# A block of spectral attention and a network of one-bit weights: weight bits in units of one 4 KB line, two buffers for prepared quarters, more units in the own tiles, token sums on GpSimd, another order of the first loads

### Which function is being tuned?

```python
def _layernorm(x, axis=-1, eps=1e-5):
    m = jnp.mean(x, axis=axis, keepdims=True)
    v = jnp.var(x, axis=axis, keepdims=True)
    return (x - m) / jnp.sqrt(v + eps)

def _L0_attn_ref(x, Wk, bk, Wv, bv, Wq, bq):          # x: (4, 8192, 1024)
    k = jnp.fft.fft(x @ Wk.T + bk)
    v = jnp.fft.fft(x @ Wv.T + bv)
    q = jnp.fft.fft(x @ Wq.T + bq)
    kv = jnp.cumsum(k * v, axis=1)
    queried = kv * jnp.conj(q)
    nrm = jnp.sqrt(jnp.sum(jnp.abs(queried) ** 2, axis=-1, keepdims=True))
    queried = queried / (1e-09 + nrm)
    return jnp.real(jnp.fft.ifft(queried)) / np.sqrt(1024).astype(np.float32)

def _L0_ffn_ref(x, k0, k1, k2, s0, s1, s2):           # k0 (2048, 4096), k1 (4096, 4096), k2 (4096, 1024), bool
    conn = lambda kb, x: x @ jnp.where(kb, 1.0, -1.0)
    h = jnp.concatenate([x, -x], axis=-1)
    h = jax.nn.relu(s0 * conn(k0, h)) * 2
    h = jax.nn.relu(s1 * conn(k1, h)) * 2
    return s2 * conn(k2, h)

xn = _layernorm(x)
out = x + _L0_attn_ref(xn, ...) + _L0_ffn_ref(xn, ...)
```

### What was edited?

The host lays the bits of each unit out as one line of 4096 bytes per partition (`kraw`), so that half a unit of layer 0 and a whole one of layers 1 and 2 is one load. The units are cut otherwise, so that one covers 1024 adjoining bytes of every prepared row. Two activations make the four quarters in `wq0` or `wq1`; two of the seven matrices' subtractions are done in place, and the other three results lie in `ws`, which has a store and a semaphore of its own. ScalarE issues the loads of units 9 and up itself. Own tiles 1 and 7 take three units each and tiles 2 to 6 take four (26 in all, 20 before); 12 stay in layer 1 of tile 0 (18 before) and four in layer 0 of tile 1. The network's own units use buffer 0 alone.

The six W loads and their transforms move from the steps 1 to 6 of the other half's LayerNorm into steps 0 to 2, two in each, and the small scale loads go ahead of the cosines. GpSimd adds the 32 blocks of normalized tokens to `xsum` as they come; TensorE then sums over 128 partitions in two matmuls, where it read all 32 blocks in 64.

```diff
@@ -136,9 +138,10 @@
-UNITS = ([(0, kp, mh) for kp in range(2) for mh in range(4)]
-         + [(1, kp, mh) for mh in range(4) for kp in range(8)]
-         + [(2, kp, 0) for kp in range(8)])
+UNITS = ([(0, mh, m) for mh in range(4) for m in range(2)]
+         + [(1, mi, kq) for mi in range(8) for kq in range(4)]
...
@@ -146,24 +149,19 @@
-OWN_UNITS = {t: range(6, 8) if t == 1 else range(8 + 3 * (t - 2), 11 + 3 * (t - 2)) for t in range(1, NST)}
-FFN_UNITS = {(1, 0): (range(26, 31), range(31, 36), range(36, 40), range(40, 44)),
-             (0, 1): (range(44, 45), range(45, 46), range(46, 47), range(47, 48))}
-SPOTS = {(0, 1, p, 3): list(FFN_UNITS[(0, 1)][p]) for p in range(4)}
-for _p, _spots in enumerate(((2, 2, 0, 1), (2, 2, 0, 1), (2, 2, 0, 0), (1, 1, 1, 1))):
-    _u = FFN_UNITS[(1, 0)][_p][0]
+OWN_UNITS, _u = {}, 6
+for _t in range(1, NST):
+    _n = 3 if _t in (1, NST - 1) else 4
+    OWN_UNITS[_t] = range(_u, _u + _n)
+    _u += _n
+SPOTS = {}
+for _l, _p, _spots in ((1, 0, (1, 1, 0, 1)), (1, 1, (1, 1, 0, 1)), (1, 2, (1, 1, 0, 1)), (1, 3, (1, 1, 0, 1)),
+                       (0, 0, (0, 0, 0, 1)), (0, 1, (0, 0, 0, 1)), (0, 2, (0, 0, 0, 1)), (0, 3, (0, 0, 0, 1))):
     for _i, _n in enumerate(_spots):
-        SPOTS[(1, 0, _p, _i)] = list(range(_u, _u + _n))
+        SPOTS[(_l, 1 - _l, _p, _i)] = list(range(_u, _u + _n))
         _u += _n
-BUF = [1 if u in range(27, 40, 2) else 0 for u in range(len(UNITS))]
-RAW_AT = {RING: [27]}
-for (_l, _t, _p, _i), _us in SPOTS.items():
-    _c = CHUNK0[(_l, _t)] + (7 * (_p + 1) + 3 if _l == 0 else 14 * _p + (2, 6, 10, 12)[_i] + 9)
-    for _u in _us:
-        if _u + 2 < len(UNITS):
-            RAW_AT.setdefault(_c, []).append(_u + 2)
+BUF = [u % 2 if u < OWN_UNITS[NST - 1][0] else 0 for u in range(len(UNITS))]
 LATE = ((), (0,), (1,), (2, 3))
...
@@ -197,9 +195,7 @@
             for p in ("k", "v", "q")}
     bvec = {p: nc.dram_tensor("b" + p, [D], F32, kind="ExternalInput")
             for p in ("k", "v", "q")}
-    k0u = nc.dram_tensor("k0u", [2 * D, F0], U8, kind="ExternalInput")
-    k1u = nc.dram_tensor("k1u", [F0, F1], U8, kind="ExternalInput")
...
@@ -331,14 +333,16 @@
                 *[(120 + 16 * i, "A" + p, [128, NDK * D], BF16, 16) for i, p in enumerate("kvq")],
                 *[(168 + 8 * i, f"xn_f{i}", [128, NDK * TST], F16, 8) for i in range(2)],
                 *[(184 + 4 * i, f"raw{i}", [128, 4 * 1024], U8, 4) for i in range(2)],
-                (192, "wp", [128, 7 * 1024], BF16, 14))
+                (192, "wq0", [128, 4 * 1024], BF16, 8),
+                (200, "ws", [128, 3 * 1024], BF16, 6))
...
                 (84, "srow", [1, D], F16, 2), (86, "t16", [1, 512], BF16, 1),
-                (192, "xn_t0", [128, NTC * D], F16, 8))
+                (192, "xn_t0", [128, NTC * D], F16, 8),
+                (200, "xsum", [128, D], F32, 4), (204, "xsum_h", [128, D], F16, 2))
     lc = layout("c",
                 (24, "z0", [128, NMB * D], BF16, 8),
...
@@ -351,7 +355,8 @@
                 (88, "squares", [128, D], BF16, 2),
                 (90, "ones", [128, TST], BF16, 1),
                 (92, "sG", [128, 8 * 512], BF16, 8),
-                (100, "xn_t", [128, NTC * D], F16, 8))
+                (100, "xn_t", [128, NTC * D], F16, 8),
+                (108, "wq1", [128, 4 * 1024], BF16, 8))
...
-    le = layout("e", (32, "wp_r1", [128, 7 * 4096], BF16, 56))
...
@@ -388,8 +391,8 @@
     xt = {p: ld["xt" + p] for p in ("P4", "P5", "P6", "P7")}
     xn_b, xa, part_b = ld["xn_b"], [ld[f"xa{i}"] for i in range(4)], [ld[f"part{i}"] for i in range(4)]
-    wp_all = [la["wp"][:].rearrange("p (r c) -> p r c", r=7),
-              le["wp_r1"][:].rearrange("p (r c) -> p r c", r=7)[:, :, 3072:4096]]
+    wq, ws = [la["wq0"], lc["wq1"]], la["ws"]
+    xsum, xsum_h = lb["xsum"], lb["xsum_h"]
...
-    def units_stored(eng, upto):
+    def quarters_stored(eng, upto):
         for buf in range(2):
             n = sum(1 for u in range(upto) if BUF[u] == buf)
             if n:
-                eng.wait_ge(s_po[buf], 32 * n)
+                eng.wait_ge(s_po[buf], 16 * n)
+    def units_stored(eng, upto):
+        quarters_stored(eng, upto)
+        eng.wait_ge(s_ps, 16 * upto)
...
     def _(sync):
+        for i, x in enumerate((s0r, s1r, s2r, maskr)):
+            sync.dma_start(s_scales[:, i:i + 1], x.ap()).then_inc(s_scal, 16)
         sync.dma_start(trig[:], trigm.ap().rearrange("(k p) m -> p k m", p=128)).then_inc(s_const, 16)
-        for i, s in enumerate((s0r, s1r, s2r, maskr)):
-            sync.dma_start(s_scales[:, i:i + 1], s.ap()).then_inc(s_const, 16)
         sync.dma_start(ident_t[:], identm.ap()).then_inc(s_const, 16)
...
-        def load_unit(u):
-            layer, kp, mh = UNITS[u]
+        def load_first(u):
             for h in range(HALF0[u], HALF0[u + 1]):
                 if h >= 2:
                     sync.wait_ge(s_pa, HALF_UNIT[h - 2] + 1)
-                if layer == 2:
-                    src, rows, cs = k2u, 0, slice(0, 512)
-                else:
-                    src = k1u if layer == 1 else k0u
-                    rows = D * (h - HALF0[u])
-                    cs = slice(mh * 512, (mh + 1) * 512)
-                half_k = F0 // 2 if layer else D // 2
-                for kh in range(2):
-                    r = rows + kh * half_k + kp * 256
-                    sync.dma_start(
-                        raw_t[h % 2][:, kh * 2048:(kh + 1) * 2048],
-                        src.ap()[r:r + 256, :].rearrange("(t p) (h c) -> p h t c", p=128, h=2)
-                        [:, :, :, cs]).then_inc(s_pl[h % 2], 16)
...
-        def transpose_own(t):
+                sync.dma_start(raw_t[h % 2][:], kraw.ap()[h]).then_inc(s_pl[h % 2], 16)
+        def write_own(t):
             sync.wait_ge(s_xn, 4 * (ln_own(t) + 1))
             sync.dma_start(
                 xn_dram.ap()[t * TST:(t + 1) * TST, :].rearrange("(j p) d -> p j d", p=128),
                 own_block(t)[:]).then_inc(s_xnw, 16)
+        def transpose_own(t):
             sync.wait_ge(s_xnw, 16 * (t + 1))
             if t >= 2:
...
-        load_unit(0)
+        load_first(0)
+        write_own(0)
         transpose_own(0)
         store_transposed(0)
-        load_unit(1)
+        load_first(1)
         gram_done(sync)
         sync.dma_start(sG[:], Gm.ap().rearrange("(k p) j -> p k j", p=128)).then_inc(s_sg, 16)
+        write_own(1)
         transpose_own(1)
-        load_unit(2)
+        load_first(2)
         store_transposed(1)
         for u in range(3, 6):
-            load_unit(u)
-        for t in range(1, NST):
-            units = list(OWN_UNITS[t])
-            for u in units[:-1]:
-                load_unit(u)
-            if t + 1 < NST:
-                transpose_own(t + 1)
-            load_unit(units[-1])
-            if t + 1 < NST:
-                store_transposed(t + 1)
-        load_unit(FFN_UNITS[(1, 0)][0][0])
+            load_first(u)
+        for t in range(2, NST):
+            if t == 2:
+                load_first(6)
+            write_own(t)
+            if t == 2:
+                load_first(7)
+            transpose_own(t)
+            if t == 2:
+                load_first(8)
+            store_transposed(t)
         sync.wait_ge(s_xn, 4 * N_LN)
         for layer, t in LAYERS:
             for i in range(CHUNKS[layer]):
                 n = CHUNK0[(layer, t)] + i
-                for u in RAW_AT.get(n, ()):
-                    load_unit(u)
                 if n >= RING:
                     sync.wait_ge(s_step, chunk_used(n - RING))
                 if layer == 0:
...
@@ -490,8 +488,8 @@
                         units_stored(sync, 8)
                     src, size = w0c.ap()[i // 7, PROD_AT[ORDER[i % 7]]], 2048
                 elif layer == 1:
-                    if t == 0 and i % 14 == 0:
-                        units_stored(sync, 16 + 8 * (i // 14))
+                    if t == 0 and i % 14 < 2:
+                        units_stored(sync, 12 + 8 * (i // 14) + 4 * (i % 14))
                     src, size = w1c.ap()[2 * (i // 14) + i % 2, PROD_AT[ORDER[i % 14 // 2]]], 4096
...
@@ -511,7 +509,7 @@
             return singles[n % 4]
-        te.wait_ge(s_const, 16 * 6)
+        te.wait_ge(s_const, 16 * 2)
         n = 0
         for i in range(6):
             te.wait_ge(s_wsd, i + 1)
@@ -556,14 +554,13 @@
                 mm = te.matmul(pd[pair][:, at:at + hi - lo], xb[:, i * 128:(i + 1) * 128], xb[:, lo:hi],
                                start=(tb == 0 and at == 0), stop=(tb == 31), skip_group_check=True)
         mm.then_inc(s_gram, 1)
+        te.wait_ge(s_xsh, 1)
         for h in range(2):
             if h == 1:
                 te.wait_ge(s_gv, 2)
             at = pd[0][0:1, 512:1024] if h == 0 else pd[1][0:1, 0:512]
-            for tb in range(32):
-                mm = te.matmul(at, one_t[:, 0:1], xn_x[:, tb * D + h * 512: tb * D + (h + 1) * 512],
-                               start=(tb == 0), stop=(tb == 31))
```

(237 more changed lines are left out.)

6 lines of the change are left out of this document (3 added, 3 removed).

### Where does the old version spend its time?

How to read it: one execution, slowest core, us unless ns; L and a number is a source line. 1 busy time by engine, 2 the same in 40 slices (tenths; PEclk the granted TensorE clock), 3 DMA queues, 4 the chain that set the end, 5 groups by cost and what they waited for, 6 DMA issues and landing times.

```text
span 3326.2 us, 57843 instructions; the slowest of 8 cores (3266.1 to 3326.2 us)
## 1 busy us (share of the span) xinstructions
PE 3015.6 (91%) x22509; PEld 2210.1 (66%) x22534; DVE 1211.6 (36%) x2490; ACT 868.2 (26%) x1268; POOL 174.8 (5%) x245
## 2 busy tenths in 40 slices
PE   2699899788877659999999999999999999999998
PEld 0243333335666546886888688778868877886884
DVE  3515766656323242215123321621341161134113
ACT  3613566665433230012002111201211120111100
POOL 0000111111011010000000000000000000000000
PEclk9788879899988879999999999999999999999999
DMA  9725777876799768545754754575465457446643
GB/s 195 187 54 111 163 160 178 176 139 136 195 208 200 142 124 273 161 134 172 222 153 132 223 173 140 167 221 152 134 212 182 145 164 221 151 135 189 193 150 113
DMA packets 336905, 555.37 MB, mean 167 GB/s; under 512 B 58112, under 2 KB 209664, under 8 KB 334592
## 3 DMA queue, kind: packets, MB, share of 16 engines
q1 hardware_dynamic: 215024, 409.05, 41.7%
q0 software_dynamic: 112400, 109.07, 17.4%
q10 hardware_dynamic: 9216, 33.56, 3.3%
HBM read 463.52 MB, written 85.98 MB: 165 GB/s over the span
## 4 chain that ended last, share of the span: by engine, by line
PE 76%; DMA 11%; ACT 4%; DVE 4%; issue 3%; SPq 1%; POOL 1%; ACTq 0%; DVEq 0%; POOLq 0%
PE pd L746 53%; PE pd L724 12%; PE pd L607 6%; DMA w1c<-wp 3%; ACT wp L837 2%; PE pd L548 2%; DMA w1c<-wp_r 2%; DMA w2c<-wp 2%; PE pd L662 2%; DMA xring<-x_extra 2%; DMA ident_t<-identm 1%; PE pd L638 1%; PE pd L564 1%; DMA w0c<-wp 0%; ACT wp_r L837 0%
## 5 line engine op out<-in xcount | busy, mean ns | idle before, releaser
L746 PE MATMUL pd<-r0P,ring 128*128 128x256 f16 x14336 | 1576.2, 273 | 63.7 <-ACT snap L939 56.6
L746 PEld LDWEIGHTS pd<-r0P,ring 128*128 128x128 fp8e4 x14336 | 1406.7, 98 | 233.7 <-issue 65.5
L939 ACT ACTIVATE snap<-pd 128x512 f32<-128x512 f32 x432 | 256.5, 596 | 1705.1 <-PE pd L746 1411.3
L1267 DVE SCALAR_TENSOR_TENSOR r1P<-pd,snap 128x512 f16<-128x512 f32 x128 | 88.1, 691 | 941.7 <-ACT snap L939 650.7
L724 PE MATMUL pd<-ring,r1P 128*128 128x512 fp8e4 x1792 | 393.2, 382 | 26.8 <-DMA ring<-w2c 21.7
L724 PEld LDWEIGHTS pd<-ring,r1P 128*128 128x128 f16 x1792 | 176.5, 99 | 240.8 <-issue 34.1
L746 PE MATMUL pd<-xtP,ring 128*128 128x256 f16 x2048 | 242.4, 278 | 34.5 <-ACT snap L939 21.7
L746 PEld LDWEIGHTS pd<-xtP,ring 128*128 128x128 fp8e4 x2048 | 199.1, 99 | 73.2 <-issue 44.7
L837 ACT ACTIVATE wp<-raw,s_scales 128x1024 bf16<-128x1024 uint8 x164 | 189.9, 1229 | 184.7 <-DMA w1c<-wp 104.9
L1267 DVE SCALAR_TENSOR_TENSOR b<-pd,snap 128x512 f16<-128x512 f32 x128 | 88.5, 691 | 400.3 <-PE pd L746 400.3
L607 PE MATMUL pd<-xn_f,Aq 128*128 128x512 f16 x512 | 137.6, 428 | 55.2 <-ACT proj L809 55.2
(11 more groups left out here) (155 smaller groups left out, 1800.4 us busy)
## 6 DMA issues: line engine op xcount, KB each, us to landing
ring<-w1c SPq DMA_DIRECT2D x448, 512.0 KB, 4.1
ring<-w0c SPq DMA_DIRECT2D x224, 256.0 KB, 2.8
ring<-w2c SPq DMA_DIRECT2D x112, 512.0 KB, 5.1
w1c<-wp POOLq DMA_DIRECT2D x50, 448.0 KB, 7.0
xring<-x_own ACTq DMA_DIRECT2D x32, 512.0 KB, 6.7
xring<-x_extra ACTq DMA_DIRECT2D x32, 512.0 KB, 6.6
raw<-k1u SPq DMA_DIRECT2D x64, 256.0 KB, 4.4
xa<-x_own POOLq DMA_DIRECT2D x32, 512.0 KB, 17.3
```

Of the source, the lines that this page charges most:

```text
L746: mm = te.matmul(bank[:, mi * 256:(mi + 1) * 256], ring[n % RING][:, at:at + 128], rhs, start=(opens and kt == 0 and mi == 0), stop=(close ...
L939: sc.activation(snap[i][q][:], banks[0][q], AF.Copy, scale=scale).then_inc(s_snap, 1)
L1267: v.scalar_tensor_tensor(dst[q], banks[bk][q], scale, snap[si][q][:], op0=OP.mult, op1=OP.add).then_inc(done, 1)
```

### What were the times without the change?

| | before |
|---|---|
| time, median of 3 | 3317.4 us (3317.17 to 3331.59) |
| time of the profiled execution | 3328.17 us |
| its span, slowest core | 3326.2 us (cores: 3266.1 to 3326.2) |
| TensorE, matmuls | 3015.6 us (91%) |
| VectorE / ScalarE / GpSimd | 1211.6 / 868.2 / 174.8 us |
| DMA | 555.37 MB, mean 167 GB/s |
| queue of GpSimd (q0) | 112400 packets, 109.07 MB, 17.4% |

### What did the forecast say?

TensorE was taken to bound the kernel, without gaps from 1290 us on. Gains of 34 + 13 + 15 + 77 = 139 us, with some 10 for the start value 149, gave 3168 us, range 3115 to 3225.

### What happened to the run time?

The edit saved 3.3% of the run time.

The changed kernel takes 3201.6 us (median of 4 runs), against 3317.4 us before, 116 us less; the ratio of the runs that can be compared is 0.967, with 0.961 to 0.973 as its 95% interval. The forecast was 3168 us, with 3115 to 3225 as the range. Some executions of every kernel here run with part of the cores at a lower granted clock and take longer; the ratios leave them out, and since before's profiled execution was of that kind on cores 0 to 3, stages are compared on core 5 of both kernels (3266.1 and 3160.1 us, 106 us apart).

The account below looks back on a forecast made before the run.

Parts of the forecast that it names:

- Network: Network's first tiles: of 107 us of TensorE waits for snapshots and late weights, 30 stay, a gain of 77 us.
- Own tiles: Own tiles: two buffers remove eviction and store waits; six more units bring about 30 us ScalarE work; gain 15 us.
- Start: Ahead of the Gram matrix: two transforms in each of three steps cut 94.0 us idle to 60, gaining 34 us.
- warning that the Gram matrix may wait for tokens: Front: x loads fall behind while the ring of six waits for ScalarE; also in the slower case, about 3340 us, chance 0.02.
- Token sums: Front: dropped matmuls free 17.0 us of TensorE; two stay and GpSimd may end late, so 13 us counted.
- the 5 us feared: Slower case: GpSimd's 32 additions take say 5 us each and slow VectorE; time about 3340 us, chance of slower 0.02.
- Start value: Units for the start value, the first of which also waited for stores: some 10 us of gain.
- Longer pieces in the stores: Network: each of the 12 units left in layer 1 stores longer pieces; no size of its own given.

### Why was the prediction right in its range and wrong in its reasons?

The main cause is the second buffer for prepared quarters. With it alone taken away the kernel lost 64 us of about 119 (ratio to the kernel before 0.983 in place of 0.964). With the units also spread as before, 20 in the own tiles, the buffer was worth 89 us (0.993 against 0.966). These kernels ran on a second chip, with plain loads of the tokens in place of transposing ones. The buffer works in the own tiles: there ScalarE evicts projections (copies them out of TensorE's banks) and prepares units in one order, and with one buffer it waited 112.6 to 132.9 us for units' stores of layer 1, with two 9.4 us (three units a tile) or 41.9 us (four). In the comparison with the kernel before, the own tiles are no shorter (539 and 540 us): what the buffer gives there pays for six more units, and the gain shows in the network that they left.

The time fell inside the range, 34 us above the point: 149 us of gain were forecast, 116 measured. That it fell inside was in part luck, since two large errors had opposite signs. By steps:

- **Network, 77 us forecast, 84 us measured.** Idle time of 107 us was to shrink to 30. The stage was right, and so was the idle time: it shrank by 67 us on core 5, and its two largest waits, for evictions and for the last weights, from 99.0 to 34.8 us on the slowest cores. The other 17 us are the same matmuls at a granted clock of 0.97 in place of 0.88, for which the forecast had no term. Six units fewer between the evictions are most of the gain: with the units put back, this stage grew by 71 us. That the gain is the units' departure was right; that it comes nearly free was not.
- **Own tiles, 15 us forecast, 0 measured (539 and 540 us).** This is the step that failed: six more units were said to bring 30 us of ScalarE work, most of it in slack. The work was 24.5 us, but it lengthened the own tiles by 58 us (471 us with 20 units and two buffers, 529 us with 26). With six more, ScalarE waits again for the stores of quarters (9.4 to 41.9 us) and VectorE for the store of the other three matrices, which have one buffer (16.4 to 60.3 us). The work was counted, the stores were not. Two buffers had been under-valued just as much: they took nearly 100 us from the own tiles (569 to 471 us), not the 42 to 51 us of waits that stood in the rows. Of it TensorE shows 61 us as shorter waits for evictions and 44 us as the same matmuls at a higher clock (other waits grew by some 7 us). The two errors hid each other.
- **The move of six units by itself** cost no more and gave no more than the runs scatter: 6 us, from 71 given in the network and 58 taken in the own tiles. For a kernel with that part alone the same sum would have been wrong by some 60 us.
- **Start, 34 us forecast for the new order of transforms.** The idle time before the transforms fell by 25 us (94 to 69 us, against 60 forecast). The forecast's warning that the Gram matrix may wait for tokens came true (8.9 us on the slowest core, 12.9 us on core 5), and between these waits TensorE's clock was 0.78 in the stretch from 150 to 200 us, where it was 1.00 before the change.
- **Token sums, 13 us forecast.** The 64 matmuls had taken 14.0 to 17.0 us. With order and sums both put back the kernel lost 13 us by the ratio and 22 us by the medians, and the first projection came 17 us later, where 47 had been forecast; the two weren't measured apart. GpSimd's additions took 2.1 us each, not the 5 us feared, and kept up with the tokens.
- **Start value, 10 us forecast.** No run isolates it; it lies in the 539 and 540 us.
- **Longer pieces in the stores** had been named only in passing. With 512-byte pieces, and so twice as many stores, put back alone the kernel lost 27 us. They belonged in the sum.

The parts taken away one by one (buffer, pieces, front, spread) cost 64, 27, 13 and 6 us, 110 of the 119. They don't simply add: spread and buffer together cost 95, not 70.

Still open: with 20 units and one buffer the new preparation took 567 to 570 us in the own tiles on the second chip, the old one 539 and 546 (cores 5 and 7) on the first. So a part of what the buffer is worth may lie in the new preparation's own need of it. In the new kernel the units stand closer together between the evictions (after numbers 9, 13 and 19, counted from 0, before after 7, 12 and 19), which a second buffer allows and a single one has to wait for; the extra store is another candidate. Neither was tried, nor two buffers in the old preparation.

### What carries over to other kernels?

Work moved into a stage with slack brings its waits along, not only its busy time: count buffers and the landing of stores in the stage that receives it, for every buffer of the chain (here `ws` stayed single). Don't read a wait's price from TensorE's idle time alone: after a pause its matmuls ran slower here, and filled a part of the time with busy time. And when two large parts of a change are forecast together, forecast each alone, since one that pays for the other leaves a right total on wrong reasons.

### What did the runs show of the hardware?

Stores of the same 37.7 MB from GpSimd's queue took 210 us of the 16 engines' time in pieces of mostly 1024 bytes (32072 packets) and 256 us in pieces of mostly 512 (61765 packets).

After an idle time of 7.27 us TensorE's next 16 matmuls of 128x512 took 5.63 us, and 16 like them before and after 3.62 us; the granted clock of the 16 was 0.68, and 1.00 up to the idle time and again from 505 us on.

One addition of 128x1024 numbers on GpSimd (f32 and f16 in, f32 out) took 2.13 us (31 of them, mean 2125 ns). The Trainium skill, "GPSIMD Engine Reference", section 3.1, gives about 2.6 cycles for an element of such an operation and 1.2 GHz beside it, an estimate of 2.2 us; the trace agrees. VectorE's statistics beside it were no slower: 683 ns before and 681 ns after.
